# Three groups of eleven token tiles in the gate stage, and h quantised one token tile at a time

**Profile.** The page is one execution under the profiler, slowest core; times in us unless marked ns, Lnnn a source line. Parts: engine busy times, 40 slices in busy tenths (PEclk is TensorE's granted clock), DMA queues, the critical chain, the costliest instruction groups (busy, mean ns, idle before and its releaser), DMA issues.

```text
span 2122.5 us, 34857 instructions; the slowest of 8 cores (2105.0 to 2122.5 us)
## 1 busy us (share of the span) xinstructions
PE 2047.8 (96%) x10466; PEld 997.1 (47%) x10466; DVE 1513.3 (71%) x2199; ACT 1152.4 (54%) x1600; POOL 511.8 (24%) x856
## 2 busy tenths in 40 slices
PE   5999899999999999999999979999999999999998
PEld 2444444444444444444444535555555555555553
DVE  4265553677754777547775997988989889888784
ACT  2322234676756688779983754555454554544430
POOL 2000000456513654025530011121221221200111
PEclk9999999999999999999999999999999999999999
DMA  9798989999998899999986221112222121221112
GB/s 227 200 252 216 224 235 251 341 331 328 312 281 298 279 325 326 279 320 306 325 269 215 82 114 46 54 52 83 69 66 81 46 76 65 68 54 40 41 53 77
DMA packets 170546, 387.78 MB, mean 183 GB/s; under 512 B 71702, under 2 KB 80230, under 8 KB 163704
## 3 DMA queue, kind: packets, MB, share of 16 engines
q1 hardware_dynamic: 135896, 278.55, 43.1%
q10 hardware_dynamic: 32592, 86.03, 10.8%
q0 software_dynamic: 1872, 20.97, 6.4%
HBM read 303.05 MB, written 88.64 MB: 185 GB/s over the span
## 4 chain that ended last, share of the span: by engine, by line
PE 84%; DMA 6%; DVE 4%; issue 2%; SPq 2%; ACT 1%; POOL 1%; DVEq 0%; ACTq 0%; POOLq 0%
PE ps L1170 42%; PE ps L1187 19%; PE ps L1225 18%; PE ps L1156 4%; DMA gate_t<-gate_prep 2%; DMA vr<-v_dram 2%; SPq L462 1%; DVE cv L777 1%; DMA gate_t<-value_prep 1%; ACT cv L1005 1%; DMA gate_t<-gw_dram 1%; DVE cv L756 0%; PE ps L1206 0%; DVE mt L870 0%; DVE hsc L908 0%
## 5 line engine op out<-in xcount | busy, mean ns | idle before, releaser
L1170 PE MATMUL ps<-gate_t,x1T 128*128 128x512 bf16 x4608 | 1002.8, 381 | 12.9 <-DMA gate_t<-gate_prep 9.8
L1170 PEld LDWEIGHTS ps<-gate_t,x1T 128*128 128x128 bf16 x4608 | 451.6, 98 | 561.3 <-issue 23.8
L1187 PE MATMUL ps<-k3w,m_t 128*128 128x386 bf16 (+1 forms) x2816 | 499.8, 323 | 18.6 <-DVE cv L777 18.1
L977 ACT ACTIVATE gr<-ps 128x1024 bf16<-128x1024 f32 x288 | 292.2, 1017 | 363.4 <-PE ps L1170 338.1
L1005 ACT ACTIVATE cv<-ps,cw_s 128x384 f32<-128x384 f32 (+1 forms) x352 | 200.5, 570 | 379.5 <-PE ps L1187 379.0
L751 DVE TENSOR_TENSOR pr<-gr,vr 128x1024 bf16<-128x1024 bf16 x256 | 176.6, 690 | 291.7 <-ACT gr L977 249.3
L1187 PEld LDWEIGHTS ps<-k3w,m_t 128*128 128x128 fp8e4 x2816 | 272.6, 98 | 238.1 <-issue 45.6
L756 DVE SCALAR_TENSOR_TENSOR cv<-ps,cw_s,cv 128x384 f32<-128x384 f32 (+1 forms) x352 | 211.9, 602 | 106.0 <-ACT cv L1005 105.6
L771 DVE TENSOR_TENSOR acc<-acc,pr 128x1024 f32<-128x1024 f32 x224 | 272.8, 1218 | 0.0
L1225 PE MATMUL ps<-m_t,hsa 128*128 128x512 fp8e4 x896 | 215.7, 379 | 0.0
L777 DVE SCALAR_TENSOR_TENSOR cv<-ps,cw_s,cv 128x384 f32<-128x384 f32 (+1 forms) x352 | 211.2, 600 | 0.0
(11 more groups left out here) (125 smaller groups left out, 1840.7 us busy)
## 6 DMA issues: line engine op xcount, KB each, us to landing
vr<-v_dram SPq DMA_DIRECT2D x259, 256.0 KB, 8.0
wf<-w_prep SPq DMA_DIRECT2D x128, 512.0 KB, 9.8
gate_t<-gw_dram SPq DMA_DIRECT2D x27, 2048.0 KB, 11.2
gate_t<-gate_prep POOLq DMA_DIRECT2D x9, 2048.0 KB, 21.0
gw_dram<-gate_t ACTq DMA_DIRECT2D x9, 2048.0 KB, 16.8
xt<-x_tm SPq DMA_DIRECT2D x32, 512.0 KB, 9.0
x_dram<-acc ACTq DMA_DIRECT2D x32, 512.0 KB, 7.3
xt<-x_dram SPq DMA_DIRECT2D x32, 512.0 KB, 3.8
```

Of the source, the lines that this page charges most:

```text
L977: E.activation(gr[:, GR_NUM[s] % 3, :], ps[:, u:u + 2, :], AF.Sigmoid).then_inc(s_ev, 1)
L1170: mm = E.matmul(ps[:, u + h, :], x1T[:, t % 9, kc, :], gate_t[:, unit % 2, kc, 512 * h:512 * h + 512], start=(kc == 0), stop=(kc == DC - 1))
L1187: mm = E.matmul(ps[:, W1_BANK[f], 0:w], m1_t[:, hc, 128 * kc:128 * kc + 128], k3w[p % 2][:, kc, 0:w], start=(kc == 0), stop=(kc == DC - 1))
```

**Timings so far.**

| | before |
|---|---|
| runs | 2123.86 and 2148.18 us, median 2136.02 us |
| the profiled execution's own time | 2124.04 us |
| its span on the slowest core | 2122.5 us |
| PE busy | 2047.8 us (96%) |
| DVE busy | 1513.3 us (71%) |
| ACT busy | 1152.4 us (54%) |
| chain that ended last | PE 84%, DMA 6%, DVE 4%, issue 2%, SPq 2% |
| moved by DMA | 387.78 MB |
| DVE busy in 40 slices, in tenths | 4265553677754777547775997988989889888784 |
| DMA busy in 40 slices, in tenths | 9798989999998899999986221112222121221112 |

**Task.**

```python
def attn(x):                      # x: [4, 8192, 1024]
    v = x @ value_W.T
    stacked = stack([v] + [roll(v, -s, axis=1) for s in (-32,-16,-4,-1,1,4,16,32)])
    gates = sigmoid(x @ gate_W.T) # nine gates of 1024
    out = sum(stacked * gates)
    return layernorm(out) * gamma + beta

def ffn(x):                       # 1024 -> 4096 -> 1024
    h = bit_linear(x, w1)         # activations to int8 by token, weights to -1, 0, 1
    h = silu(depthwise_conv1d(h, conv_w, conv_b))    # three taps along the tokens
    return bit_linear(h, w2)      # h is quantised by its largest absolute value per token

x = x + layernorm(attn(layernorm(x)))
x = x + layernorm(ffn(layernorm(x)))
```

**Change tried.** The tiles form three groups of eleven entries (ten tiles and the halo, then eleven and eleven), so each unit is loaded three times. The first group starts with twelve value tiles whose transposes PE makes, in place of ten. x1T has twelve slots in place of nine, acc twenty in place of seventeen, the weight staging buffer wf three in place of four. Eleven chains in place of eight run in the feed-forward stage, one each 18 ticks from tick 55 of it in place of one each 32 from tick 27; five of them are parked as before. Spacing of the other chains is five ticks in place of seven. In the feed-forward stage h is quantised in pieces of eight chunks x 128 tokens (twelve for a period of 384), with the scale first copied by ACT from PSUM to SBUF, and the second layer waits for the pieces of its own token tile and runs 49 ticks behind. The steps that find the largest value have tick tables of their own, and eight-deep convolution buffers are used for 34 chunks in place of 42.

```diff
-NSTART = 10
-GROUPS = [list(range(8)) + [HALO]] + [list(range(8 * g, 8 * g + 8)) for g in range(1, 4)]
-V_POS = [list(range(NSTART))] + [[8 * g + 2 + i for i in range(8) if 8 * g + 2 + i < NV] for g in range(1, 4)]
+NSTART = 12
+GROUPS = [list(range(10)) + [HALO], list(range(10, 21)), list(range(21, 32))]
+V_POS = [list(range(NSTART)), list(range(12, 23)), list(range(23, NV))]
...
-NACC = 17
-SPACE = 7
+NACC = 20
+SPACE = 5
...
-LATE = NQ - 8
+LATE = NQ - 11
 for _q in range(LATE, NQ):
-    CSTART[_q] = NS + 27 + 32 * (_q - LATE)
+    CSTART[_q] = NS + 55 + 18 * (_q - LATE)
...
-    return 8 + (q - LATE) % 3 if q >= LATE else q % NACC
-PARKED = list(range(LATE + 3, NQ))
+    return chain_slot(q - 3) if q in PARKED else q % NACC
+PARKED = list(range(LATE + 3, NQ - 3))
...
-NWF = 4
-ABS_AT = {92 + 3 * c // 2: c for c in range(NW)}
+NWF = 3
+ABS_AT = {98 + 3 * c // 2: c for c in range(NW)}
...
-QUANT_AT = {W_STEP + 5 + 7 * c // 4: c for c in range(NW)}
+QUANT_AT = {W_STEP + 5 + 5 * c // 3: c for c in range(NW)}
...
-LAG = 54
+LAG = 49
...
...
+NC1 = 34
-MTR_AT = {HC * p + (43 if p == 0 else 39): p for p in range(NP)}
-SBC_AT = {HC * p + (44 if p == 0 else 43): p for p in range(NP)}
+MTR_AT = {HC * p + (42 if p == 0 else 40): p for p in range(NP)}
+SBC_AT = {HC * p + (46 if p == 0 else 44): p for p in range(NP)}
+HMX_AT = {HC * p + 40: p for p in range(NP)}
+DIAG_AT = {HC * p + 42: p for p in range(NP)}
+SCP_AT = {HC * p + (45 if p == 0 else 44): p for p in range(NP)}
+NQP = [4 * n for n in NTT]
+QCUM = [sum(NQP[:p]) for p in range(NP + 1)]
+QI_AT = {HC * p + (46 if p == 0 else 45) + 8 * i // NTT[p]: (p, i) for p in range(NP) for i in range(NQP[p])}
+AND_AT = {HC * p + 7 + 4 * b: (p, b) for p in range(NP) for b in range(8) if p != 1}
+AND_AT.update({t: (1, b) for b, t in enumerate((50, 51, 53, 55, 57, 59, 63, 67))})
+MAX_AT = {t + 1: pb for t, pb in AND_AT.items() if pb[1]}
...
-                        piece = h_chunks(HC * p + 4 * b, 4, n)
-                        E.tensor_tensor(piece.bitcast(I16), piece, ps[:, 7:8, 0:n].broadcast_to([128, 4, n]), ALU.mult).then_inc(s_qi, 1)
+                if f in QI_AT:
+                    p, i = QI_AT[f]
+                    tt, b = divmod(i, 4)
+                    piece = h_chunks(HC * p + 8 * b, 8, 384)[:, :, 128 * tt:128 * tt + 128]
+                    E.wait_ge(s_scp, p + 1)
+                    E.wait_ge(s_max, 7 * p + 7)
+                    E.tensor_tensor(piece.bitcast(I16), piece, hscale[:, :, 128 * tt:128 * tt + 128].broadcast_to([128, 8, 128]),
+                                    ALU.mult).then_inc(s_qi, 1)
...
+                    E.activation(hscale[:, 0, 0:n], ps[:, 7, 0:n], AF.Copy).then_inc(s_scp, 1)
...
-                        if tt == 0 and kc % 4 == 0:
-                            E.wait_ge(s_qc, 8 * p + kc // 4 + 1)
+                        if kc % 8 == 0:
+                            E.wait_ge(s_qc, QCUM[p] + 4 * tt + kc // 8 + 1)
```

More of the change, by code:

```diff
@@ L97 @@
 LN_AT = {}
-for _g in range(1, 4):
+for _g in range(1, len(GROUPS)):
     for _i, _k in enumerate(V_POS[_g]):
-        LN_AT[USTART[10 * (_g - 1)] + (12 if _g == 1 else 6) + 8 * _i] = _k
+        LN_AT[USTART[10 * (_g - 1)] + (14 + 7 * _i if _g == 1 else 6 + 9 * _i)] = _k
 LN_AT_OF = {k: tick for tick, k in LN_AT.items()}
 NW = 64
-NWF = 4
-ABS_AT = {92 + 3 * c // 2: c for c in range(NW)}
+NWF = 3
+ABS_AT = {98 + 3 * c // 2: c for c in range(NW)}
 T_TOT = max(ABS_AT) + 4
 W_STEP = T_TOT + 4
-QUANT_AT = {W_STEP + 5 + 7 * c // 4: c for c in range(NW)}
+QUANT_AT = {W_STEP + 5 + 5 * c // 3: c for c in range(NW)}
 T_QEND = max(QUANT_AT)
@@ L143, in bank @@
     return 2 * ((p + 2 - NPS) % 4)
-IN_PLACE = [k for g, tiles in enumerate(GROUPS) for k in V_POS[g] if V_ORDER[k] != HALO and V_ORDER[k] in tiles]
+NOT_FREE = {19, 20, 30, 31}
+IN_PLACE = [k for g, tiles in enumerate(GROUPS) for k in V_POS[g] if V_ORDER[k] in tiles and V_ORDER[k] != HALO and V_ORDER[k] not in NOT_FREE]
 GR_USER = [s for s in range(NS) if STEPS[s][0] == "g" or STEPS[s][1] not in IN_PLACE]
@@ L166 @@
 W1_PREV = [max((g for g in range(max(f - 8, 0), f) if W1_BANK[g] == W1_BANK[f]), default=None) for f in range(W1T)]
-MTR_AT = {HC * p + (43 if p == 0 else 39): p for p in range(NP)}
-SBC_AT = {HC * p + (44 if p == 0 else 43): p for p in range(NP)}
-TAP_AT = [max(f - 3, 0) if f < NF1 else f for f in range(W1T)]
+NC1 = 34
[4 more added lines that the diff above has]
+SCP_AT = {HC * p + (45 if p == 0 else 44): p for p in range(NP)}
+TAP_AT = [max(f - 3, 0) if f < NC1 else f for f in range(W1T)]
+NQP = [4 * n for n in NTT]
[4 more added lines that the diff above has]
+MAX_AT = {t + 1: pb for t, pb in AND_AT.items() if pb[1]}
 def cv_prev(f):
-    if f < NF1:
+    if f < NC1:
         return f - 8 if f >= 8 else None
-    return f - 4 if f >= NF1 + 4 else None
+    return f - 4 if f >= NC1 + 4 else None
 def y_done(p, tt):
@@ L191, in build_program @@
 def build_program():
-    nc = bass.Bass("TRN2", target_bir_lowering=False)
+    nc = bass.Bass("TRN2", target_bir_lowering=False, dynamic_dma_scratch_size=2048)
     stack = contextlib.ExitStack()
@@ L218, in build_program @@
     m2_d = nc.dram_tensor("m2_dram", [128, HC, D // 2], BF16, kind="Internal").ap()
-    top = [17408]
+    top = [3072]
     def alloc(name, shape, dtype, at=None):
@@ L260, in build_program @@
     beta, _ = alloc("beta_s", [128, D], F32)
-    wf, wf_off = alloc("wf", [128, NWF, D], F32)
+    wq8, wq8_off = alloc("wq8", [128, 4, D], F8)
+    wf, _ = alloc("wf", [128, NWF, D], F32)
     gate_t, gate_off = alloc("gate_t", [128, 2, DC, D], BF16)
-    x1T, x1_off = alloc("x1T", [128, 9, DC, 128], BF16)
-    wq8, _ = alloc("wq8", [128, 4, D], F8)
+    x1T, x1_off = alloc("x1T", [128, 12, DC, 128], BF16)
     xv, xv_off = alloc("xv", [128, D], F32)
@@ L282, in build_program @@
     assert top[0] <= 229376, top[0]
-    m1_t, _ = alloc("m1_t", [128, HC, D], F8, at=wf_off)
+    m1_t, _ = alloc("m1_t", [128, HC, D], F8, at=wq8_off)
     m2_t, _ = alloc("m2_t", [128, HC, D], F8, at=gate_off + 16384)
-    hsa, _ = alloc("hsa", [128, 32, 384], BF16, at=acc_off)
+    hsa, _ = alloc("hsa", [128, 32, 384], BF16, at=acc_off + 13 * 4096)
     hsb, _ = alloc("hsb", [128, 32, 384], BF16, at=vr_off)
[L288 to L291, removed]
+    hsc, _ = alloc("hsc", [128, 16, 384], BF16, at=acc_off + 7 * 4096)
+    k3w = [alloc("k3w0", [128, DC, 400], BF16, at=acc_off)[0],
+           alloc("k3w1", [128, DC, 400], BF16, at=acc_off + 19 * 4096)[0]]
+    yt, _ = alloc("yt", [128, 2, D], F32, at=acc_off + 5 * 4096)
     cv4, _ = alloc("cv4", [128, 4, 384], F32, at=xv_off)
+    hscale, _ = alloc("hscale", [128, 1, 384], F32, at=acc_off + 6400)
     cv8, _ = alloc("cv8", [128, 8, 384], F32, at=gate_off + 16384)
@@ L316, in build_program @@
     s_mm, s_w1, s_mtr, s_sbc, s_wmm = (semaphore(n) for n in ("mm", "w1", "mtr", "sbc", "wmm"))
-    s_ev, s_sqa, s_sqb, s_sqr, s_x3, s_rnd, s_wab, s_wrnd, s_tap, s_silu, s_yev = (
-        semaphore(n) for n in ("ev", "sqa", "sqb", "sqr", "x3", "rnd", "wab", "wrnd", "tap", "silu", "yev"))
+    s_ev, s_sqa, s_sqb, s_sqr, s_x3, s_rnd, s_wab, s_wrnd, s_tap, s_silu, s_scp, s_yev = (
+        semaphore(n) for n in ("ev", "sqa", "sqb", "sqr", "x3", "rnd", "wab", "wrnd", "tap", "silu", "scp", "yev"))
     s_x1b, s_mvv, s_hx, s_bn, s_prod, s_add, s_d1, s_d2, s_p3, s_mx, s_k3 = (
@@ L329, in cv @@
     def cv(f, n):
-        return cv8[:, f % 8, 0:n] if f < NF1 else cv4[:, f % 4, 0:n]
+        return cv8[:, f % 8, 0:n] if f < NC1 else cv4[:, f % 4, 0:n]
     def h_chunks(c, k, n):
@@ L359, in x1_slot @@
     def x1_slot(k):
-        return 8 if k == 0 else (k - 1) % 9
+        return 11 if k == 0 else (k - 1) % 12
     def x1t_done(k):
@@ L385, in wld_done @@
     def wld_done(c, second):
-        return 16 * (c // NWF + 1 + (NW // NWF if second else 0))
+        return 16 * (c // NWF + 1 + (len(range(c % NWF, NW, NWF)) if second else 0))
     def vst_done(k):
-        return 16 * (k // 10 + 1) + (16 if k % 10 == 0 else 0)
+        return 16 * (k // NSTART + 1) + (16 if k % NSTART == 0 else 0)
     def v_needed(t, j):
@@ L401, in x2st_done @@
     def x2st_done(q):
-        return 16 * len([r for r in range(q + 1) if r % NACC == q % NACC and CHAIN_TILE[r] != HALO])
+        return 16 * len([r for r in range(q + 1) if r % 8 == q % 8 and CHAIN_TILE[r] != HALO])
     with nc.Block() as block:
@@ L426, in load_v @@
                     for k in range(stored[0] + 1, v_needed(t, j) + 1):
-                        E.wait_ge(s_vst[k % 10], vst_done(k))
+                        E.wait_ge(s_vst[k % NSTART], vst_done(k))
                         stored[0] = k
@@ L455, in _ @@
                     E.dma_start(out=wf[:, k % NWF, :], in_=token_rows(x_d, V_ORDER[k], 0)).then_inc(s_xe[k % NWF], 16)
[L457 to L460, removed]
+                for g in range(1, len(GROUPS)):
+                    for k in V_POS[g]:
+                        before = max(V_ORDER[k] - 12, GROUPS[g - 1][0])
```

(101 more changed lines are left out.)

10 lines of the change are left out of this document (4 added, 6 removed).

**Effect.** New time over old: 1.0121, so slower.

The changed kernel is slower by 1.2%: the ratio to the kernel before is 1.0121, with a 95% interval of 1.0071 to 1.0171. The median of eleven runs is 2157.97 us (before, over ten runs, 2123.95 us), and the profiled execution took 2155.35 us. The forecast was 2106 us.

What follows compares the result with a forecast made beforehand. PE, busy 96% of the span with the number of matmuls unchanged, was taken to bound both stages. The terms -15 - 8 + 5 = -18 us from 2124 us gave 2106 us, range 2088 to 2128 us.

Steps and rivals of the forecast that it cites:

- the passes after the first: Gate stage, later passes over the gate weights: they hide their loads already, so the saved fourth pass brings nothing there.
- The first pass: First pass over the gate weights: of 21 us PE loses to idle time and a lower clock, 15 us come back.
- The feed-forward stage: Feed-forward stage: about 8 us won back at its start, against about 5 us more of PE's waits for the convolution.
- its start: Start of the feed-forward stage, where PE has only the first layer: about 8 us of idle time and lower clock return.
- a fuller DVE: Feed-forward stage: DVE gets denser multiplies and three more chains, so PE's waits for the convolution grow by about 5 us.
- Both of its reasons: Start of the feed-forward stage: five fewer first-layer-only ticks, and no late chain before tick 55, return about 8 us.
- DVE's load: DVE's multiplies for a period go from eight of 1.75 us (14.0 us) to twelve of about 1.22 us (14.6 us).
- the cost put on it: PE's waits for the convolution, 18.1 us before, grow by about 5 us as DVE gets fuller.
- The other side that the prediction named: DVE falls behind in feed-forward ticks 55 to 250; PE pays most of some 30 us added work, giving 2150 us.

**Why the prediction was wrong.**

The prediction was 2106 us, with a range of 2088 to 2128 us; the kernel took a median of 2157.97 us, and is 1.2% slower than before, not 0.8% faster.

**The main cause.** SyncE's queue stands still at a wait that the new spacing of the chains moved ahead of what it waits for: 232.3 us in the gate stage, 19.6 us before. The load of a chain's residual input needs a slot that the chain two before frees 12 ticks after its start. At seven ticks of spacing the load stood 14 ticks after that start, at five it stands 10. The loads behind it are late: ACT waits 115.7 us for pieces of the feed-forward weights (72.1 + 43.6; 18.6 us before) and empties no PSUM meanwhile, and PE waits 35.6 us for ACT's copies of gate results out of PSUM, a wait that was not among its longest before. With only this load moved four ticks down in SyncE's list, SyncE's wait fell to 4.2 us, ACT's to 36.3 us, PE's was gone from its longest, and the kernel took 2104.34 us, ratio 0.9896. With only the spacing set to five in the kernel before, that kernel took 2162.07 us, ratio 1.0168. With only the staging buffer for weight pieces cut from four pieces to three in the kernel before, PE had no such wait of over 2.2 us on the core that was compared. The Trainium skill ("DMA: Bandwidth & Descriptors", section "Anatomy of one DMA — SWDGE (gpsimd) path") says that a wait for a semaphore takes place on the sequencer that issues the DMA, before dispatch, not in the DMA engines; the trace agrees, with one gap of 22.8 us in which SyncE issued nothing, and a DMA that was busy for 0.63 of the 40 us around it.

**The step that failed** is the one on the passes after the first: that they hide their loads already, so that nothing changes there. It looked at how many bytes are loaded and how much work hides them, and left out that the spacing of the chains goes from seven ticks to five, which decides when SyncE can issue the loads. One token tile through one 1024x1024 weight is 3.45 us of matmuls. The second and third group are 219 of these, or 755.6 us; they took 821.2 us (398.24 to 1219.40 us). The loss is 65.6 us, where the later three groups of the kernel before lost 5.9 us (239 tiles are 824.6 us, from 341.57 to 1172.07 us). These 60 us are absent from the sum. The slowest core is no exception: on the eight cores this loss is 42 to 66 us, and 1 to 7 us before.

**The first pass: right in size on the slowest core, and not on every core.** Of 21 us that PE lost to idle time and a lower clock, 15 us were expected back. The first group before had 296.1 us of work for PE (82 tiles at 3.45 us, nine halo steps at 0.97 us, ten transposes at 0.45 us) and ended at 341.57 us; now it has 366.0 us (102 tiles, nine halo steps, twelve transposes) and ended at 398.24 us. The loss fell from 45.5 to 32.2 us, by 13 us. PE's wait for the f32 gate weights is 0.8 us in place of 9.8 us. But the 21 us were read on the slowest core. On the eight cores the loss before was 33.3 to 45.5 us, and now it is 29.1 to 33.0 us, so four of them gained only 1 to 5 us.

**The feed-forward stage: right in sign, wrong in size.** The sum had -8 us for its start and +5 us for a fuller DVE, together -3 us; the stage is 16 us shorter. At the start, where the first layer runs alone, PE idles for 7.5 us in place of 14.7 us, so that term was about right. Both of its reasons show there: with the late chains started at tick 27 again this part took 83.6 us in place of 76.5 us, and with 54 ticks between the layers again PE idled 10.1 us in it. But over the whole stage they are worth little or less than nothing: with the early chains back it was only 2 us longer, and with the 54 ticks back it was 8 us shorter. The rest of the stage was to lose 5 us and did not: it took 857.9 us against 857.4 us before, though five ticks of the first layer, about 6.5 us of matmuls, moved into it from the start. What gained there is not known; the quantising by token tile and the new tick tables were never tested apart.

**DVE's load: right; the cost put on it: not seen.** Twelve multiplies at an estimated 1.22 us were expected for a period, and the row says 1.219 us:

```profile
L930 DVE TENSOR_TENSOR hsa<-hsa,hscale 128x1024 int16<-128x1024 bf16 x52 | 63.4, 1219 | 0.3 <-ACT hscale L1053 0.3
```

DVE is busy for 187.5 us of 200 between 1600 and 1800 us (179.0 before). But PE's waits for the convolution, which were to grow by about 5 us, are 18.6 us against 18.1 us. The other side that the prediction named, DVE falling behind in the feed-forward stage for 2150 us, came near the measured time by luck: that stage became shorter, and the time was lost in the gate stage.

**The sum again.** -13 us (first pass) + 60 us (later passes) - 16 us (feed-forward stage) is +31 us, the difference of the two spans (2153.8 and 2122.5 us). In the kernel with the moved load the first pass ends at 397.01 us (-14 us), the later passes lose 15.9 us (+10 us), and the feed-forward stage gives -16 us: -20 us, for a span of 2102.4 us. That this is near the forecast of 2106 us is luck as well: the forecast had 0 us for the later passes and -3 us for the feed-forward stage, and the two errors nearly cancel.

**What to carry to other kernels.**

When a constant in a fixed schedule of ticks changes, list for every queue each wait with the tick that it stands at and the tick of what it waits for; a load into a ring of n slots has to stand behind the step of n rounds earlier that frees its slot, and the sign of that difference told here what no busy share did. A queue that issues loads for several consumers is shared by them: SyncE is not among the busy times of the profile's page, and its stall shows only in its own waits, and as a DMA that is less busy where engines wait for it. To test a suspect, move the one wait and leave the rest, and put the one constant into the other kernel. And where a term is read on the slowest core, look whether the other cores show it too.

**What the runs showed that was not expected.**

- Short idle times of PE came with a lower clock. In the changed kernel from 900 to 1020 us, PE was busy for 30.6 to 34.4 us of each 40 us, with idle pieces of up to 5.4 us, and the mean granted clock was 0.91 of 2.4 GHz; in the stretch before it was 1.00. With the load moved, the next such stretch is full and at 1.00. The first fence is of the changed kernel, the second of the one with the load moved.

```profile
860.00:900.00 40.00, 39.79 (x183) 18.12 (x186) 22.91 (x25) 32.44 (x37) 19.43 (x31) 1.00 0.60 214
900.00:940.00 40.00, 30.59 (x124) 12.77 (x125) 23.87 (x28) 25.62 (x29) 19.32 (x25) 0.91 0.63 212
```

```profile
900.00:940.00 40.00, 40.00 (x187) 18.16 (x186) 33.93 (x42) 39.08 (x44) 29.56 (x38) 1.00 0.94 309
```

- Issuing a DMA transpose holds SyncE for much longer than a plain load, 1.25 to 4.91 us against 0.3 to 0.6 us for most of the others. In the changed kernel eleven of them stand between the weight loads at the group's edge:

```profile
396.20 0.52 SPq L518 DMA_DIRECT2D wf<-w_prep  x1
...
397.40 4.91 SPq L482 DMA_TRANSPOSE x1T<-x_dram  x1
...
406.23 1.25 SPq L482 DMA_TRANSPOSE x1T<-x_dram  x1
```

  The 10 us of idle time that stay from 400 to 600 us once the load is moved lie there, from 411 to 448 us. In that kernel the chain that ended last runs through these transposes up to 423 us, and then through one weight piece (`wf<-w_prep`), issued at 424.89 us right behind a 2 MB gate weight and 19.1 us on its way. The longest idle piece of PE, 7.33 us, ends 3.5 us after it has landed. How much of the 10 us each of the two costs was not tested.
- A shorter distance between the two layers was not cheaper: 49 ticks gave 934 us and 54 ticks 926 us for the feed-forward stage. PE's longest wait for the convolution between 1400 and 1600 us is 3.25 us with 49 ticks, and 0.48 us with 54.
